# A four-layer graph attention kernel: the spread of w in two rounded passes, and the mean read in a PSUM bank

## The chip, the cores and the metric

The kernel runs on one core of a Trainium2 chip. Times are device microseconds of one execution on that core; the number that counts is the median of several runs.

## The reference, cut to what matters

Four graph attention layers run over x (8192 nodes, 128 features) and one adjacency matrix adj (8192 x 8192, int32). Each layer makes a score s of the receiving node and t of the sending node, a softmax over the neighbours, the weighted sum of the features, adds x and normalises.

```python
e = leaky_relu((Wh @ a1)[:, None] + (Wh @ a2)[None, :], negative_slope=alpha)
attention = softmax(where(adj > 0, e, NEG), axis=1)
x = layernorm(x + attention @ Wh)       # layer 3: x + elu(attention @ Wh)
```

Layer 0 has no W, layer 1 has no leaky_relu (so s falls out of its softmax), layers 2 and 3 have both. A node without neighbours gets the mean over all nodes.

## The kernel before

The kernel never makes a softmax row by row. With leaky_relu the weight of a pair is the larger of two products of exponentials, so a tile of weights is max(w of the row, c of the column) times the adjacency bit. Here w is an exponential of s, one number per receiving node, and c and v are exponentials of t, one number per sending node; v is multiplied into the features (y).

Each layer runs over S = 16 superblocks of 512 receiving nodes (TILES = 4 tiles of 128). A superblock has PARTS = 4 parts m of CHUNKS = 8 pairs of chunks, so NC = 32 chunk pairs c; each chunk is 128 sending nodes. For each chunk, `step` (VectorE, line 940) builds a 128 x 512 tile of weights out of the row w, the column c and the bits; for layer 1 (line 937) it only converts the bits. In layer 0 a pair goes straight to TensorE (line 720). In layers 2 and 3 the first chunk of a pair (`full`) is multiplied in float32 (line 764). The second one (`split`) is rounded by ScalarE to a high part (`split_hi`, line 589), GpSimd subtracts that to get the low part (`split_lo`, line 345), and TensorE multiplies three times with rounded operands (lines 771, 772, 774). The buffers are rings of RING = 8, so VectorE can be eight pairs ahead of TensorE.

The row w. ScalarE (`make_diag`, line 472) writes four 128 x 128 diagonals (line 487), each the identity scaled by the column of w of one tile. TensorE (`spread_w`, line 663) multiplies a matrix of ones by them, which puts w of 512 nodes on every partition. In layer 0 ScalarE copies the result out of PSUM (`keep_w`, `w_rows`); in layers 2 and 3 `step` reads it in banks 6 and 7. In layer 0 this is done for superblock s + 1 while s runs: w by ScalarE in part 1, after the mask copies and before the normalisation; the spread by TensorE at the end of part 2. In layers 2 and 3 the diagonals come after the high part of chunk pair 3, the spread after chunk pair 6. For superblock 0 of a layer all this stands in `between`.

The mean. In `between`, GpSimd's sums of all rows of X go to TensorE, which makes the mean (times W) in bank 0. ScalarE copies it to `mean` in SBUF (line 522), and TensorE waits for that copy before the layer starts. `tail` (VectorE) reads it per superblock: after `flag`, `den` and `rinv` it makes G for four tiles (line 968: mean x flag + X; in layer 3 line 972: mean x flag), then Z out of the natural sums in PSUM (line 976), then the moments. In layers 0 to 2 the products for the scores of the next layer follow in part 3 (line 820, two SBUF operands). The tail of superblock s - 1 runs in part 1 of superblock s, between the steps.

The order on GpSimd. In `between` it makes the maximum of the scores over the partitions (line 382); then come the low values of y (`low_values`), in layer 0 sums of X (line 330) and the products for y (line 393), and `zero_sums`. In layers 0 and 1 it then runs, per superblock, `norm` (lines 321, 323) and `add_new` (line 330, the sum over the new rows); in layers 2 and 3 these stand between the subtractions of line 345. ScalarE's normalisation (line 550) waits for `norm`, and `add_new` waits for ScalarE. SP only moves adjacency tiles and masks.

Of the kernel before, what the change touches and what calls it, by code (L numbers as in the profile page):

```python
# [6 lines left out]
P = 128  # L7
D = 128
TILES = 4
W = TILES * P  # L10
# [8 lines left out]
SLOPE = [0.01, None, 0.2, 0.2]  # L19
# [6 lines left out]
ALU = mybir.AluOpType  # L26
ACT = mybir.ActivationFunctionType
AX = mybir.AxisListType
F32 = mybir.dt.float32
# [17 lines left out]
def gat4(nc, x, adj, a0, w1, b1, a1, w2, b2, a2, w3, a3, out):  # L47
    N = x.shape[0]
    NB = N // P
# [6 lines left out]
    with ExitStack() as ctx:  # L56
        def sb(name, shape, dt, stack=ctx):
            return stack.enter_context(nc.sbuf_tensor(name, shape, dt))

        def sem(name):  # L60
            return ctx.enter_context(nc.semaphore(name))

        X = sb("X", [P, NB, D], F32)
        w_rows = sb("w_rows", [P, 2, W], F32)
        mask = sb("mask", [P, PARTS, TILES * PCOLS], U8)
        ident = sb("ident", [P, P], F32)
        ones = sb("ones", [P, P], F32)
# [10 lines left out]
        scores = sb("scores", [P, NB, 2], F32)  # L78
        tcol = sb("tcol", [P, NB], F32)
        wcol = sb("wcol", [P, NB], F32)  # L80
        w_diag = sb("w_diag", [P, TILES, P], F32)
        tpart = sb("tpart", [P, 1], F32)
        tmax = sb("tmax", [P, 1], F32)
        sbias = sb("sbias", [P, 1], F32)
# [22 lines left out]

        with ExitStack() as stack:
            pair = sb("pair", [P, RING, 2, W], F32, stack)
            y = sb("y", [P, NB, VC], F32, stack)  # L110

            arows[0] = sb("arows0", [P, 2, D], F32, stack)
            avec = sb("avec", [P, 2, P], F32, stack)
            WT = sb("WT", [P, D], F32, stack)
            bcols = sb("bcols", [P, P], F32, stack)
            adj_in = sb("adj_in", [P, TILES, PCOLS], I32, stack)
            bytes_in = sb("bytes_in", [P, TILES, PCOLS], U8, stack)
# [78 lines left out]
        s_scored = sem("s_scored")  # L196
        w_asked = sem("w_asked")
        w_made = sem("w_made")
        diag_made = sem("diag_made")
        w_spread = sem("w_spread")  # L200
        w_kept = sem("w_kept")
# [20 lines left out]

        NAT = ps[:, 2:4, :].rearrange("p k (t e) -> p (k t) e", t=2)
        X_SUM = ps[:, 3, 0:1]
        MEAN_BANK = 0
        HAS_S = (0, 2, 3)
        s_before = {l: sum(S for k in HAS_S if k < l) for l in range(LAYERS)}

# [80 lines left out]
        def _(pool):  # L309
# [8 lines left out]
            def norm(l, s):  # L318
# [3 lines left out]
                pool.wait_ge(rstd_made, l * S + s + 1)  # L322
                nc.gpsimd.tensor_tensor(shift[:, :], minus[:, :], rstd[:, :], ALU.mult).then_inc(norm_ready, 1)  # L323

            def add_x(l, s, rows):

                n = (l + 1) * S + s

                pool.wait_ge(x_added, n) if not (isinstance(n, int) and n == 0) else None
                nc.gpsimd.tensor_tensor(xsums[:, :, :], xsums[:, :, :], rows, ALU.add).then_inc(x_added, 1)  # L330
# [49 lines left out]
            for l in range(LAYERS):  # L380
                pool.wait_ge(tpart_made, l + 1)
                nc.gpsimd.partition_all_reduce(tmax[:, :], tpart[:, :], P, RMAX).then_inc(tmax_made, 1)
                if l:
                    for q in range(S if l == 1 else AHEAD):
                        low_values(l, q)
                if l == 0:
                    for q in range(S // 2, S):
                        add_input(q)
                    for m in range(1, PARTS):

                        pool.wait_ge(exps_made, 1)
                        b = slice(PB * m, PB * (m + 1))
                        nc.gpsimd.tensor_tensor(
                            y[:, b, 0:D], X[:, b, :],
                            vcol[:, b].rearrange("p (q a) -> p q a", a=1).broadcast_to([P, PB, D]),
                            ALU.mult).then_inc(y0_more, 1)
                if l < LAYERS - 1:
                    zero_sums(l)
                if l < 2:
# [12 lines left out]
        def _(act):  # L412
# [59 lines left out]
            def make_diag(l, s):  # L472

                n = w_count(l, s)
                if l == 0:
                    w = wcol[:, bass.ds(TILES * s, TILES)]
                    act.wait_ge(w_asked, s + 1)

                    act.sem_inc(act_waited, 1)
                    nc.scalar.activation(w, w, ACT.Exp, scale=1.0 - SLOPE[l]).then_inc(w_made, 1)  # L480
                    act.wait_ge(w_made, s + 1)
                if not (isinstance(n, int) and n == 0):

                    act.wait_ge(w_spread, n)
                act.sem_inc(act_waited, 1)
                for t in range(TILES):
                    last = nc.scalar.activation(w_diag[:, t, :], ident[:, :], ACT.Identity,
                                                scale=wcol[:, bass.ds(TILES * s + t, 1)])
                last.then_inc(diag_made, 1)

            def keep_w(l, s):
# [8 lines left out]
            def between(l):  # L500
                if l:

                    act.wait_ge(x_kept, 16 * (l * S + 1))
                act.wait_ge(exponents_made, l + 1)
                if l != 1:
                    nc.scalar.activation(ccol[:, :], ccol[:, :], ACT.Exp)
                    if l:
                        nc.scalar.activation(wcol[:, :], wcol[:, :], ACT.Exp, scale=1.0 - SLOPE[l])
                nc.scalar.activation(vcol[:, :], vcol[:, :], ACT.Exp).then_inc(exps_made, 1)
                act.wait_ge(exps_made, l + 1)  # L510
                if l in HAS_S:
# [9 lines left out]
                act.wait_ge(mean_summed, l + 1)  # L521
                nc.scalar.activation(mean[:, :], ps[:, MEAN_BANK, 0:D], ACT.Copy).then_inc(mean_kept, 1)
                if l == 0:
                    sign_piece(0, 1)
# [100 lines left out]
        def _(pe):  # L625
# [37 lines left out]
            def spread_w(l, s):  # L663

                n = w_count(l, s)
                pe.wait_ge(diag_made, n + 1)
                if l == 0 and not (isinstance(n, int) and n == 0):

                    pe.wait_ge(w_kept, n)
                pe.matmul(w_sums(l, s), ones[:, :], w_diag[:, :, :].rearrange("p t i -> p (t i)"),  # L670
                          start=True, stop=True).then_inc(w_spread, 1)

            def between(l):
                if l == 0:
# [9 lines left out]
                for t in range(TILES):  # L684
# [1 line left out]
                last.then_inc(x_summed, 1)  # L686

                pe.wait_ge(xrows_made, l + 1)
                of_mean = pe.matmul(ps[:, MEAN_BANK, 0:D], xrows[:, :], Wl[l][:, :] if l else ident[:, :],
                                    start=True, stop=l not in bias_rows)  # L690
                if l in bias_rows:
                    of_mean = pe.matmul(ps[:, MEAN_BANK, 0:D], ident[:, :], bias_rows[l][:, :],
                                        start=False, stop=True)
                of_mean.then_inc(mean_summed, 1)
                if l > 1:
# [1 line left out]
                if l == 0:  # L697

                    pe.wait_ge(y0_made, 2)
                pe.wait_ge(mean_kept, l + 1)  # L700

            def superblock0(s, slot, first, last):

# [97 lines left out]
        def _(dve):  # L801
            chain = Chain(dve, vec_step)
            nc.vector.memset(ones[:, :], 1.0).then_inc(fills_made, 1)
            nc.vector.memset(zeros[:, :], 0.0).then_inc(fills_made, 1)

            def compare_piece(s, m, t):
                g = s * PARTS + m
# [138 lines left out]
            def tail(l, s, slot, base):  # L946
# [11 lines left out]
                chain.then(nc.vector.tensor_tensor(den[:, :], got[:, :, D], flag[:, :], ALU.add))  # L958
                chain.then(nc.vector.reciprocal(rinv[:, :], den[:, :]))
                yield  # L960
                dve.wait_ge(mean_kept, l + 1)

                dve.wait_ge(scored, (l + 1) * S + (s if l < LAYERS - 1 else 0))
                if l == LAYERS - 1:
                    dve.wait_ge(x_new, l * S + s)
                for t in range(TILES):
                    if l < LAYERS - 1:
                        g = nc.vector.scalar_tensor_tensor(G[:, t, :], mean[:, :], flag[:, t:t + 1],  # L968
                                                           X[:, bass.ds(TILES * s + t, 1), :].rearrange("p a d -> p (a d)"),
                                                           ALU.mult, ALU.add)  # L970
                    else:
                        g = nc.vector.tensor_scalar(G[:, t, :], mean[:, :], flag[:, t:t + 1], None, ALU.mult)
                chain.then(g)
                yield
                for t in range(TILES):
# [94 lines left out]
```

## Time and profile before

| | |
|---|---|
| median of 3 runs | 3437.01 us (3436.67 to 3439.28) |
| profiled execution | 3441.41 us, of which the span is 3439.6 us |
| mean granted clock of TensorE | 0.98 |
| busy | TensorE 3253.3 us (95%), VectorE 3227.4 (94%), GpSimd 1539.4 (45%), ScalarE 1399.0 (41%) |
| layer 0 | from the first product at 65.5 us, superblocks of 66.5 us, at every second one some 72 |
| layer 1 | TensorE from 1183 us, superblocks of 29.9 us |
| layer 2 | from the first product at 1692.7 us, superblocks of 54.1 us |
| layer 3 | from the first product at 2580.0 us, superblocks of 52.9 us |

Matmuls are pipelined and their ends are modelled, so a matmul's row can be longer than the distance to the next one's start; the time that TensorE spends is read from starts. A float32 matmul stands as two rows. Idle time in brackets is the engine's time before the row, with what ended it; "issue" is time in which it waited for nothing that the profile shows. Short instructions of one line that follow each other are merged, with their count.

### The profile page before, as it was taken

What the parts mean: (1) busy time and instruction counts of PE and PEld (TensorE: products, weight loads), DVE (VectorE), ACT (ScalarE), POOL (GpSimd) and SP (SyncE); (2) the same over time, 40 slices, a digit from 0 to 9 for tenths busy, and PEclk for the clock granted to TensorE, in tenths of its full rate; (3) what the DMA queues carried; (4) which work ended last, traced back from release to release, by engine and by line L of the source; (5) the groups of instructions that cost most, each with busy time, mean ns of one, the idle gap of its engine ahead of it and who ended that gap; (6) DMA issues with size and microseconds to landing.
All of it is one profiled execution on the core that took longest, in us unless ns stands there. A gap on an engine that the chain in (4) does not pass through costs nothing.

```text
span 3439.6 us, 57264 instructions
## 1 busy us (share of the span) xinstructions
PE 3253.3 (95%) x16957; PEld 2458.8 (71%) x16957; DVE 3227.4 (94%) x6665; ACT 1399.0 (41%) x2191; POOL 1539.4 (45%) x1282
## 2 busy tenths in 40 slices
PE   3999999999999799999799999999979999999998
PEld 3999999999999678888565555555545555555555
DVE  8998899989989799999899999999989999999998
ACT  2554454455545410000344444444436444444443
POOL 3000000000000211111487777878768877777776
PEclk8999999999999899999899999999989999999999
DMA  6887788877878334444222222222212222222220
GB/s 240 319 332 290 307 315 319 316 295 297 333 294 324 120 141 156 144 148 152 92 77 90 79 80 78 91 80 89 79 68 77 89 79 78 96 85 76 91 79 31
DMA packets 87531, 561.13 MB, mean 163 GB/s; under 512 B 10384, under 2 KB 11536, under 8 KB 21776
## 3 DMA queue, kind: packets, MB, share of 16 engines
q1 hardware_dynamic: 75840, 541.10, 42.0%
q10 hardware_dynamic: 11472, 17.44, 1.4%
q8 instruction: 97, 1.59, 0.2%
q14 instruction: 122, 1.00, 0.1%
HBM read 474.62 MB, written 71.30 MB: 159 GB/s over the span
## 4 chain that ended last, share of the span: by engine, by line
PE 48%; issue 18%; POOL 18%; DVE 12%; ACT 2%; DVEq 0%; POOLq 0%; ACTq 0%; DMA 0%
PE ps L720 17%; POOL split_lo L345 16%; PE ps L758 13%; PE ps L764 8%; DVE pair L940 4%; PE ps L774 3%; PE ps L772 2%; PE ps L771 2%; PE ps L638 2%; DVE split L940 1%; DVE bytes_in L812 1%; POOL xsums L330 1%; POOL rstd L321 1%; DVE bits_r L937 1%; DVE G L968 1%
## 5 line engine op out<-in xcount | busy, mean ns | idle before, releaser
L345 POOL TENSOR_TENSOR split_lo<-split,split_hi 128x512 fp32r<-128x512 f32 x1024 | 1290.6, 1288 | 334.2 <-ACT split_hi L589 331.7
L764 PE MATMUL ps<-full,y_full 128*128 128x512 f32 x2048 | 1047.6, 593 | 3.5 <-DVE full L940 3.5
L720 PE MATMUL ps<-y,pair 128*128 128x129 f32 x8192 | 973.4, 277 | 13.7 <-DVE pair L940 13.7
L720 PEld LDWEIGHTS ps<-y,pair 128*128 128x128 f32 x8192 | 948.8, 193 | 25.9 <-DVE pair L940 18.4
L589 ACT ACTIVATE split_hi<-split 128x512 fp32r<-128x512 f32 x1024 | 625.5, 628 | 826.6 <-DVE split L940 784.5
L771 PE MATMUL ps<-split_hi,y_split_r 128*128 128x512 f32 x1024 | 811.8, 793 | 0.0
L940 DVE SCALAR_TENSOR_TENSOR full<-ps,ccol,mask 128x512 f32<-128x512 f32 x1024 | 761.8, 744 | 22.4 <-PE ps L764 0.9
L940 DVE SCALAR_TENSOR_TENSOR split<-ps,ccol,mask 128x512 f32<-128x512 f32 x1024 | 759.8, 742 | 0.0
L940 DVE SCALAR_TENSOR_TENSOR pair<-w_rows,ccol,mask 128x512 f32<-128x512 f32 x1024 | 719.5, 759 | 3.5
L321 POOL TENSOR_TENSOR rstd<-spread,power 128x4 f32<-128x4 f32 x64 | 75.8, 1184 | 1343.4 <-DVE minus L1002 1343.4
L758 PE MATMUL ps<-bits_r,y_r 128*128 128x512 f32 x2048 | 472.1, 391 | 10.0 <-issue 6.2
L764 PEld LDWEIGHTS ps<-full,y_full 128*128 128x128 f32 x2048 | 383.9, 189 | 100.5 <-issue 20.7
L758 PEld LDWEIGHTS ps<-bits_r,y_r 128*128 128x128 f32 x2048 | 384.4, 189 | 91.6 <-issue 6.4
L452 ACT ACTIVATE mask<-ps 128x1024 uint16<-128x1024 uint16 x256 | 261.7, 1023 | 456.8 <-PE ps L638 455.8
L774 PE MATMUL ps<-split_lo,y_split_r 128*128 128x512 f32 x1024 | 419.8, 410 | 24.3 <-POOL split_lo L345 23.0
L772 PE MATMUL ps<-split_hi,y_split_r 128*128 128x512 f32 x1024 | 406.4, 397 | 0.0
L937 DVE CAST bits_r<-mask 128x512 fp32r<-128x512 uint8 x1024 | 387.2, 448 | 13.4 <-PE ps L758 5.6
L771 PEld LDWEIGHTS ps<-split_hi,y_split_r 128*128 128x128 f32 x1024 | 193.9, 189 | 251.9 <-issue 195.8
L772 PEld LDWEIGHTS ps<-split_hi,y_split_r 128*128 128x128 f32 x1024 | 194.7, 190 | 242.1 <-issue 241.8
L812 DVE TENSOR_SCALAR bytes_in<-adj_in 128x2048 uint8<-128x2048 int32 x192 | 234.5, 1222 | 77.3 <-ACT mask L452 72.4
L774 PEld LDWEIGHTS ps<-split_lo,y_split_r 128*128 128x128 f32 x1024 | 192.2, 188 | 122.9 <-POOL split_lo L345 84.5
L550 ACT ACTIVATE Xnew<-Z,shift,rstd 128x128 f32<-128x128 f32 x256 | 105.0, 481 | 218.1 <-POOL shift L323 218.1
(104 smaller groups left out, 1764.9 us busy)
## 6 DMA issues: line engine op xcount, KB each, us to landing
adj_in<-in_adj_dram SPq DMA_DIRECT2D x256, 1024.0 KB, 6.8
mask<-mask_scratch SPq DMA_DIRECT2D x192, 1024.0 KB, 4.8
mask_scratch<-mask SPq DMA_DIRECT2D x64, 1024.0 KB, 4.2
X<-Xnew ACTq DMA_DIRECT2D x48, 256.0 KB, 4.1
X<-in_x_dram SPq DMA_DIRECT2D x4, 1024.0 KB, 11.4
out_dram<-Xnew ACTq DMA_DIRECT2D x16, 256.0 KB, 2.0
arows<-in_L_gnn_a_dram ACTq DMA_DIRECT2D x1, 128.0 KB, 6.0
W<-in_L_gnn_W_fc_dram ACTq DMA_DIRECT2D x1, 64.0 KB, 10.0
```

Source lines behind the costliest of these rows:

```text
L345: nc.gpsimd.tensor_tensor(split_lo[:, c % RING, :], split[:, c % RING, :], split_hi[:, c % RING, :].bitcast(F32), ALU.subtract).then_inc(l ...
L452: nc.scalar.activation(halves[:, m, t, :], ps[:, 4 + t, :].bitcast(U16), ACT.Copy)\
L589: nc.scalar.activation(split_hi[:, c % RING, :], split[:, c % RING, :], ACT.Copy)\
L720: mm = pe.matmul(sums0(slot)[:, t, 0:VC], pair[:, c % RING, b, t * P:(t + 1) * P], y[:, PB * m + 2 * c + b, :], start=False, stop=end and ...
L758: mm = pe.matmul(to, y1_r[:, 2 * c + b, part, :], bits_r[:, c % RING, b, :], start=opens and b + part == 0, stop=ends and b + part == 2, s ...
L764: pe.matmul(to, y_full[:, c, :], full[:, c % RING, :], start=opens, stop=False, skip_group_check=True).then_inc(full_free, 1)
L771: pe.matmul(to, y_split_r[:, c, 0, :], high, start=False, stop=False, skip_group_check=True)
L772: pe.matmul(to, y_split_r[:, c, 1, :], high, start=False, stop=False, skip_group_check=True)
L774: pe.matmul(to, y_split_r[:, c, 0, :], low, start=False, stop=ends, skip_group_check=True).then_inc(split_free, 1)
L812: nc.vector.tensor_scalar(bytes_in[:, t, :], adj_in[:, t, :], 0.0, None, ALU.is_gt)\
L937: done = nc.vector.tensor_copy(weights, bits)
L940: done = nc.vector.scalar_tensor_tensor(weights, rows.rearrange("p (t i) -> p t i", t=TILES), ccol[:, bass.ds(PB * m + c * 2 + b, 1)], bit ...
```

## The change

The diagonals become `w_diag[P, 2, TILES, P]` with rounded (float32r) numbers. ScalarE rounds w to `w_high`, GpSimd subtracts it from w (`low_w`), and ScalarE writes eight diagonals, four of the high and four of the low half. TensorE multiplies rounded ones by both, two passes that add up in one bank. In layer 0 `low_w` runs per superblock, ahead of `norm`; in layers 2 and 3 once for all 64 columns, right after the maximum over partitions. The mean of layers 1 to 3 stays in PSUM, in bank 4, and `tail` reads it there; ScalarE's copy and TensorE's wait for it remain in layer 0 alone. `w_rows` moves into the memory that layer 0 alone uses.

```diff
+            def low_w(n, columns):
+                pool.wait_ge(w_high_made, n + 1)
+                nc.gpsimd.tensor_tensor(w_low[:, columns], wcol[:, columns], w_high[:, columns].bitcast(F32),
+                                        ALU.subtract).then_inc(w_low_made, 1)
...
                 nc.gpsimd.partition_all_reduce(tmax[:, :], tpart[:, :], P, RMAX).then_inc(tmax_made, 1)
+                if l == 0:
+                    low_w(0, slice(0, TILES))
+                elif l > 1:
+                    low_w(S + l - 2, slice(0, NB))
...
+                    with pool.Fori(0, S - 2) as s:
+                        low_w(s + 2, bass.ds(TILES * (s + 2), TILES))
+                        norm(l, s)
+                        add_new(l, s)
...
+                    nc.scalar.activation(w_high[:, bass.ds(TILES * s, TILES)], w, ACT.Copy).then_inc(w_high_made, 1)
...
                 for t in range(TILES):
-                    last = nc.scalar.activation(w_diag[:, t, :], ident[:, :], ACT.Identity,
-                                                scale=wcol[:, bass.ds(TILES * s + t, 1)])
+                    nc.scalar.activation(w_diag[:, 0, t, :], ident[:, :], ACT.Identity,
+                                         scale=wcol[:, bass.ds(TILES * s + t, 1)])
+                act.wait_ge(w_low_made, s + 1 if l == 0 else S + l - 1)
+                act.sem_inc(act_waited, 1)
+                for t in range(TILES):
+                    last = nc.scalar.activation(w_diag[:, 1, t, :], ident[:, :], ACT.Identity,
+                                                scale=w_low[:, bass.ds(TILES * s + t, 1)])
                 last.then_inc(diag_made, 1)
...
-                        nc.scalar.activation(wcol[:, :], wcol[:, :], ACT.Exp, scale=1.0 - SLOPE[l])
+                        nc.scalar.activation(wcol[:, :], wcol[:, :], ACT.Exp, scale=1.0 - SLOPE[l])\
+                            .then_inc(w_made, 1)
+                        act.wait_ge(w_made, S + l - 1)
+                        nc.scalar.activation(w_high[:, :], wcol[:, :], ACT.Copy).then_inc(w_high_made, 1)
...
-                pe.matmul(w_sums(l, s), ones[:, :], w_diag[:, :, :].rearrange("p t i -> p (t i)"),
-                          start=True, stop=True).then_inc(w_spread, 1)
+                for part in range(2):
+                    last = pe.matmul(w_sums(l, s), ones_r[:, :],
+                                     w_diag[:, part, :, :].rearrange("p t i -> p (t i)"),
+                                     start=part == 0, stop=part == 1)
+                last.then_inc(w_spread, 1)
...
-                pe.wait_ge(mean_kept, l + 1)
+                    pe.wait_ge(mean_kept, 1)
...
-                dve.wait_ge(mean_kept, l + 1)
+                dve.wait_ge(mean_summed if l else mean_kept, l + 1)
...
-                        g = nc.vector.scalar_tensor_tensor(G[:, t, :], mean[:, :], flag[:, t:t + 1],
+                        g = nc.vector.scalar_tensor_tensor(G[:, t, :], mean_of(l), flag[:, t:t + 1],
...
-                        g = nc.vector.tensor_scalar(G[:, t, :], mean[:, :], flag[:, t:t + 1], None, ALU.mult)
+                        g = nc.vector.tensor_scalar(G[:, t, :], mean_of(l), flag[:, t:t + 1], None, ALU.mult)
```

## Rows read from the trace of the kernel before

**Rows 1.** Stretches: start:end, length, then busy us of PE, PEld, DVE, ACT, POOL

```profile
2024.36:2078.48 54.12, 53.11 (x172) 30.84 (x171) 53.53 (x102) 22.96 (x41) 42.92 (x36) 1.00 0.23 83
2849.02:2901.90 52.88, 52.23 (x172) 31.16 (x170) 51.91 (x91) 22.95 (x43) 41.17 (x35) 1.00 0.23 84
176.90:243.40 66.50, 65.79 (x583) 64.84 (x582) 63.34 (x115) 35.06 (x34) 3.27 (x3) 1.00 0.84 320
```

**Rows 2.** Timeline of PE in a layer 3 superblock: start us, us, instruction

```profile
2847.28 1.05 PE L740 MATMUL ps<-Wnat,aggr 128*128 128x129 f32 x8
2848.17 1.02 PE L764 MATMUL ps<-full,y_full 128*128 128x512 f32 x2
...
2849.73 1.02 PE L764 MATMUL ps<-full,y_full 128*128 128x512 f32 x2
...
2855.95 1.02 PE L670 MATMUL ps<-w_diag,ones 128*128 128x512 f32 x2
2856.80 1.02 PE L764 MATMUL ps<-full,y_full 128*128 128x512 f32 x2
```

**Rows 3.** Timelines in layer 0, and one wait of its 100 to 1100 us

```profile
306.00 1.64 ACT L550 ACTIVATE Xnew<-Z,shift,rstd 128x128 f32<-128x128 f32 x4
...
307.80 2.11 POOL L330 TENSOR_TENSOR xsums<-xsums,Xnew 128x512 f32<-128x512 f32 x1 [7.01 <-ACT Xnew L550]
...
308.69 9.05 DVE L940 SCALAR_TENSOR_TENSOR pair<-w_rows,ccol,mask 128x512 f32<-128x512 f32 x12
...
311.17 2.05 PE L720 MATMUL ps<-y,pair 128*128 128x129 f32 x16 [0.96 <-DVE pair L940]
...
PE ps L720 <- DVE pair L940: 12.9, 14, 1.0
```

**Rows 4.** Timeline of DVE: a steady tail of layer 2, and its last tail

```profile
2026.37 2.59 DVE L968 SCALAR_TENSOR_TENSOR G<-mean,flag,X 128x128 f32<-128x128 f32 x4
...
2558.85 1.14 DVE L968 SCALAR_TENSOR_TENSOR G<-mean,flag,X 128x128 f32<-128x128 f32 x4
```

**Rows 5.** Groups by line, layers 2 and 3: count | busy us, mean ns

```profile
L968 DVE SCALAR_TENSOR_TENSOR G<-mean,flag,X 128x128 f32<-128x128 f32 x60 | 40.7, 736 | 0.0
L976 DVE SCALAR_TENSOR_TENSOR Z<-ps,rinv,G 128x128 f32<-128x128 f32 x60 | 16.8, 343 | 0.0
...
L972 DVE TENSOR_SCALAR G<-mean,flag 128x128 f32<-128x128 f32 x60 | 68.6, 1202 | 0.0
```

**Rows 6.** Timelines of POOL and DVE at the start of the kernel

```profile
41.00 11.47 POOL L330 TENSOR_TENSOR xsums<-xsums,X 128x512 f32<-128x512 f32 x8 [6.98 <-issue]
52.42 10.88 POOL L393 TENSOR_TENSOR y<-X,vcol 128x2048 f32<-128x2048 f32 x3
...
42.62 0.28 DVE L853 COPY WT<-ps 128x128 f32<-128x128 f32 x1
...
42.82 1.47 DVE L855 TENSOR_SCALAR avec<-ones,acol 128x128 f32<-128x128 f32 x2
```

**Rows 7.** Timelines of POOL, ACT, PE and DVE at the start of layer 2

```profile
1686.03 0.38 POOL L382 PARTITION_ALL_REDUCE tmax<-tpart  x1 [5.93 <-issue]
1693.24 0.72 POOL L357 TENSOR_TENSOR y_split_r<-y_split_raw,y_split_r 128x256 fp32r<-128x256 f32 x1 [6.83 <-issue]
...
1688.43 1.28 ACT L487 ACTIVATE w_diag<-ident,wcol 128x128 f32<-128x128 f32 x4 [0.15 <-ACT vcol L509]
...
1689.76 2.07 PE L670 MATMUL ps<-w_diag,ones 128*128 128x512 f32 x2 [0.46 <-ACT w_diag L487]
...
1692.71 0.74 DVE L940 SCALAR_TENSOR_TENSOR full<-ps,ccol,mask 128x512 f32<-128x512 f32 x1
```

**Rows 8.** Timeline of POOL from the border of a layer 3 superblock

```profile
2845.60 11.18 POOL L345 TENSOR_TENSOR split_lo<-split,split_hi 128x512 fp32r<-128x512 f32 x9 [4.44 <-ACT split_hi L589]
```

**Rows 9.** PE at the turn of the layer 0 loop: timeline, and waits in total

```profile
270.40 0.61 PE L709 MATMUL ps<-zeros 128*128 128x258 bf16 x2 [2.98 <-issue]
...
PE ps L709 <- issue: 19.9, 6, 3.7
```

More of the change, by code:

```diff
@@ L63, in gat4 @@
         X = sb("X", [P, NB, D], F32)
-        w_rows = sb("w_rows", [P, 2, W], F32)
         mask = sb("mask", [P, PARTS, TILES * PCOLS], U8)
@@ L80, in gat4 @@
         wcol = sb("wcol", [P, NB], F32)
-        w_diag = sb("w_diag", [P, TILES, P], F32)
+        w_diag = sb("w_diag", [P, 2, TILES, P], F32R)
+        w_high = sb("w_high", [P, NB], F32R)
+        w_low = sb("w_low", [P, NB], F32)
+        ones_r = sb("ones_r", [P, P], F32R)
         tpart = sb("tpart", [P, 1], F32)
@@ L109, in gat4 @@
             pair = sb("pair", [P, RING, 2, W], F32, stack)
+            w_rows = sb("w_rows", [P, 2, W], F32, stack)
             y = sb("y", [P, NB, VC], F32, stack)
@@ L198, in gat4 @@
         w_made = sem("w_made")
+        w_high_made = sem("w_high_made")
+        w_low_made = sem("w_low_made")
+        ones_cast = sem("ones_cast")
         diag_made = sem("diag_made")
@@ L224, in gat4, with mean_bank, mean_of @@
         X_SUM = ps[:, 3, 0:1]
-        MEAN_BANK = 0
+        def mean_bank(l):
+            return 4 if l else 0
+        def mean_of(l):
+            return ps[:, mean_bank(l), 0:D] if l else mean[:, :]
         HAS_S = (0, 2, 3)
@@ L398, in _ @@
                     zero_sums(l)
-                if l < 2:
+                if l == 0:
+                    low_w(1, slice(TILES, 2 * TILES))
+                    with pool.Fori(0, S - 2) as s:
+                        low_w(s + 2, bass.ds(TILES * (s + 2), TILES))
+                        norm(l, s)
+                        add_new(l, s)
+                    for s in (S - 2, S - 1):
+                        norm(l, s)
+                        add_new(l, s)
+                elif l == 1:
                     with pool.Fori(0, S) as s:
@@ L520, in between @@
                         keep_piece(0, 0, t)
-                act.wait_ge(mean_summed, l + 1)
-                nc.scalar.activation(mean[:, :], ps[:, MEAN_BANK, 0:D], ACT.Copy).then_inc(mean_kept, 1)
                 if l == 0:
+                    act.wait_ge(mean_summed, 1)
+                    nc.scalar.activation(mean[:, :], ps[:, mean_bank(0), 0:D], ACT.Copy).then_inc(mean_kept, 1)
                     sign_piece(0, 1)
@@ L669, in spread_w @@
                     pe.wait_ge(w_kept, n)
-                pe.matmul(w_sums(l, s), ones[:, :], w_diag[:, :, :].rearrange("p t i -> p (t i)"),
-                          start=True, stop=True).then_inc(w_spread, 1)
+                if isinstance(n, int) and n == 0:
+                    pe.wait_ge(ones_cast, 1)
+                for part in range(2):
[3 more added lines that the diff above has]
+                last.then_inc(w_spread, 1)
             def between(l):
@@ L688, in between @@
                 pe.wait_ge(xrows_made, l + 1)
-                of_mean = pe.matmul(ps[:, MEAN_BANK, 0:D], xrows[:, :], Wl[l][:, :] if l else ident[:, :],
+                if l == 1:
+                    pe.wait_ge(piece_kept, TILES * PARTS * S)
+                of_mean = pe.matmul(ps[:, mean_bank(l), 0:D], xrows[:, :], Wl[l][:, :] if l else ident[:, :],
                                     start=True, stop=l not in bias_rows)
                 if l in bias_rows:
-                    of_mean = pe.matmul(ps[:, MEAN_BANK, 0:D], ident[:, :], bias_rows[l][:, :],
+                    of_mean = pe.matmul(ps[:, mean_bank(l), 0:D], ident[:, :], bias_rows[l][:, :],
                                         start=False, stop=True)
@@ L804, in _ @@
             nc.vector.memset(zeros[:, :], 0.0).then_inc(fills_made, 1)
+            dve.wait_ge(fills_made, 1)
+            nc.vector.tensor_copy(ones_r[:, :], ones[:, :]).then_inc(ones_cast, 1)
             def compare_piece(s, m, t):
```

## The prediction

> **What bounds the kernel now.** I read the kernel by superblock, first the busy times of one superblock in each layer, then the order of time around the places that the change touches. In layer 2 VectorE is busy 53.53 of 54.12 us, in layer 3 51.91 of 52.88 [rows 1]; the rest are the short gaps between instructions that depend on each other, and I find no wait of VectorE in these superblocks. TensorE looks as busy, but its ends are modelled, so I count starts: one chunk pair takes 2849.73 - 2848.17 = 1.56 us, the natural sums 0.89, the spread of w 0.85 [rows 2]. 32 chunk pairs and these two make 32 x 1.56 + 0.89 + 0.85 = 51.6 us. So VectorE sets both layers, and TensorE stands 2.5 us behind it in layer 2 and 1.3 us in layer 3. In layer 0 it is the other way: VectorE is busy 63.34 of 66.50 us, and what TensorE waits for there is once per superblock the products of chunk pair 2 of part 2 (0.96 us, 12.9 us in 14 times) [rows 1, 3]. Layer 1 has no w and TensorE never lacks work there; its mean read stays on an engine with time to spare, so I count nothing for it.
>
> **The mean in a PSUM bank, layer 2.** While GpSimd is still subtracting, the four instructions for G cost 2.59 us; in the last tail, with GpSimd idle, the same four cost 1.14 [rows 4]. Over the layer one G instruction has a mean of 736 ns [rows 5]. So the excess is waiting for GpSimd's instruction to end, not work. Its mark is two operands in SBUF (mean and X). The instruction for Z has the form that G gets, one operand in PSUM and one in SBUF, and its mean is 343 ns [rows 5]. At the start of the kernel copies out of PSUM take 0.28 us while GpSimd adds without a pause from 41.00 on, and the VectorE instructions from SBUF right behind take 1.47 us for two [rows 6]. I take 1.14 us for four G instructions out of PSUM: 2.59 - 1.14 = 1.45 us saved in each steady superblock. VectorE is the bound and 1.45 is less than the 2.5 us to TensorE, so all of it counts: 14 x 1.45 = 20.3 us (the tail of the first superblock I leave out, since that one runs behind GpSimd). Bounds: nothing, if the wait moves to the score products (below), and 2.9 x 14 = 41 us, where TensorE with its shorter spread takes over.
>
> The Trainium skill (VectorE: DVE Perf Modes, "The TRN2 errata") gives an instruction from PSUM a fixed 120 cycles and one from SBUF 58, which would speak against this read. Worked out from it, as an estimate, each G would cost 65 ns more and layer 2 some 3.6 us more. The rows show no such difference between Z and an undisturbed G [rows 4, 5], so the sum goes without it.
>
> **The mean, layer 3.** G there is a product with a flag alone, from SBUF, of 1202 ns mean [rows 5], that is some 4.6 us a superblock. Out of PSUM I price four at 4 x 0.28 = 1.1 us by the copies in [rows 6]; 3.5 us leave VectorE, 52.9 - 3.5 = 49.4 us. TensorE now ends last: 51.6 less what the spread saves (0.38, next part) is 51.2 us. So a superblock goes from 52.88 to 51.2, and 14 of them give 14 x 1.68 = 23.5 us; the other 1.8 us turn into a wait of VectorE for a free ring slot. Bounds 10 us (TensorE keeps its present stalls, part of them at the superblock's border) to 25 us.
>
> **The spread in two rounded passes.** A chunk pair is one float32 matmul and three rounded ones: (1.56 - 0.85) / 3 = 0.237 us for a rounded pass [rows 2]. Two are 0.47 in place of 0.85, 0.38 us less. In layer 0, where TensorE is the bound, 15 x 0.38 = 5.7 us (0 to 6). In layer 2 it is hidden behind VectorE, in layer 3 it stands in the 51.2 above.
>
> **What it adds on ScalarE and GpSimd.** Each superblock of layers 0, 2 and 3 gets four more diagonals on ScalarE, 1.28 us [rows 7]; layer 0 a small copy too (0.2) and a small subtraction on GpSimd. In layers 2 and 3 the four stand ahead of the high part of chunk pair 4. At that time GpSimd works through nine subtractions without a pause, from 2845.60 to 2856.78 [rows 8], so ScalarE is ahead of it and a delay of 1.2 us costs at most some tenths: I take 0, and 0 to 1.2 us a superblock as bounds. The wait for the low half is over there long before; GpSimd makes it once for the whole layer.
>
> In layer 0 GpSimd now waits for the high half ahead of the norm, and behind that wait stand norm and the sum over the new rows; behind ScalarE's wait stand its normalisation and the mask copies. ScalarE is busy 35 of 66.5 us [rows 1], so the mask copies catch up. But the normalisation, now at 306.00, moves by 1.5 us, and with it GpSimd's sum, now at 307.80, to about 309.3. Today that sum (2.11 us) holds up the first of the two products of chunk pair 2, from 308.69 on, and that is the 0.96 us wait of TensorE at 311.17 [rows 3]. The second product starts at 309.35. If the sum comes after it, TensorE's wait is gone, and chunk pair 3 has more time; if before, it stays. Bounds: 13 us saved to 14 us lost (a second product hit). I take 8 us saved.
>
> **The starts of the layers.** After the maximum over partitions (1686.03) GpSimd does nothing before 1693.24, though its operand was there [rows 7]. The new subtraction for the low half of w queues right there, and now w hangs on it: 1693.24 + 0.3 (64 columns, from the 0.72 us of 256) + 1.28 (low diagonals) + 1.0 (two passes where four took 2.07 at the low clock) + 0.3 for the hand-overs = 1696.1. Today VectorE begins its first product at 1692.71, when it has made y. 3.4 us later, in layers 2 and 3: 7 us lost (4 to 9). ScalarE's high values of y queue behind the same wait and are late too, and the added diagonals meet a first superblock in which ScalarE has y to make: 1 us each, 2 in all (0 to 3). In layer 0 GpSimd is back at 41.00 [rows 6]; w, and with it TensorE's constants, come some 4 us later. But VectorE's products of the constants go through only between GpSimd's three products for y, which end at 63.3 [rows 6], and GpSimd is later by the one small subtraction: 0.5 us lost (0 to 4). ScalarE's copy of the mean (and TensorE's wait for it) is off no path, since TensorE waits for y longer. The copy of the ones lies under the first loads.
>
> The Trainium skill (GPSIMD Engine Reference, "Instruction dispatch") says that the first call of a freshly loaded GpSimd routine pays some 6 us for loading. If that were a matter of the first call alone, the 7 us would be near 0. The trace has the gap again late in the kernel [rows 7], so the sum keeps it.
>
> **Sum.** -5.7 - 8 + 0.5 (layer 0), -20.3 + 3.5 + 1 (layer 2), -23.5 + 3.5 + 1 (layer 3) = -48 us. The profiled execution took 3441.4 us, 4.4 over the median of the runs, 3437.0; I subtract from the median: 3389 us.
>
> **Rivals.** (a) Layer 2 gains little: the score products of Xnew, two operands in SBUF, meet GpSimd's subtractions as G does, and GpSimd's backlog could move there by the time that VectorE saves. Against it: GpSimd is idle inside the tail, between G and the scores, so it should arrive there as today. Time 3389 + 17 = 3406. (b) The reverse: the scores meet GpSimd less and TensorE becomes the bound in layer 2 too, 54.1 - 51.2 = 2.9 us a superblock: 3389 - 20 = 3369. (c) The change does not do what it says: the read out of PSUM waits for GpSimd just the same. Then layers 2 and 3 keep their times, the starts cost 9 us, layer 0 gains 13: 3433, no difference. Against it stand the copies at the start and the large products, which read w out of PSUM beside GpSimd without a wait. (d) Slower: loop code. TensorE stands still for 2.98 us at the turn of its layer 0 loop, 19.9 us in 6 times, for no reason that the profile shows [rows 9]. ScalarE's and GpSimd's loop bodies grow. Were ScalarE to pay 3 us at each of its 28 turns in layers 2 and 3, TensorE, which eats within a few chunk pairs of ScalarE, would lose most of it: 28 x 3 = 84 us, 3389 + 84 = 3473; it turns the sign from 1.7 us a turn on. Against it: these loops show no such stop today, their bodies are much shorter than that of TensorE in layer 0, and TensorE's own grow by nothing (a float32 matmul already counts as two).
>
> **How the numbers follow.** Forecast 0.66, (a) 0.13, (b) 0.09, (c) 0.06, (d) 0.06. The bounds of layer 0's wait and of the starts spread the forecast over about 3372 to 3402; with (a) and (b) the range is 3367 to 3410. About 0.2%, 7 us, is what a measurement of this kernel can tell from no change: faster 0.88 (forecast, a, b), same 0.06 (c), slower 0.06 (d).
>
> **What would show it.** G at about 1.1 us for four in both layers, with GpSimd busy beside it; superblocks of 52.7 us in layer 2 with VectorE full, of 51.2 us in layer 3 with VectorE waiting for TensorE; two matmuls of 0.24 us a start for the spread; the first product of layers 2 and 3 some 3.5 us later behind the maximum; in layer 0 no wait of TensorE for chunk pair 2. Wrong would be: G still near 2.6 us, longer score products in layer 2, ScalarE's high parts late after the diagonals, or a TensorE wait for the low part at each superblock's start.

## The result and the profile after

The changed kernel takes 3386.2 us (median of 4 runs, 3384.2 to 3390.7) against 3436.8 for the kernel before on the same chip: a ratio of 0.985, 95% interval [0.984, 0.987], 51 us less. The profiled execution spans 3384.8 us, 54.8 less than that of before.

One superblock each of layers 2, 3 and 0, with the columns of [rows 1] (start:end, length, busy us of PE, PEld, DVE, ACT, POOL); from here on, line numbers (L872) are those of the kernel that ran:

```profile
2054.50:2107.27 52.77, 51.97 (x172) 31.08 (x171) 52.18 (x103) 23.97 (x45) 42.98 (x36) 1.00 0.23 85
2863.02:2914.26 51.24, 51.24 (x172) 31.33 (x170) 50.28 (x90) 24.19 (x47) 41.61 (x35) 1.00 0.25 87
184.21:249.65 65.44, 65.44 (x584) 64.92 (x582) 63.32 (x115) 37.33 (x40) 11.96 (x4) 1.00 0.84 327
```

Layer 2 lost 1.35 us a superblock, layer 3 lost 1.64, and in layers 3 and 0 TensorE is now busy from border to border. GpSimd's busy time in layer 0 grew from 3.27 to 11.96 us; its sum over the new rows takes 7.4 us there in place of 1.4, beside VectorE's products, and `norm` and the new subtraction make up the rest. Nobody waits for the sum; what ScalarE waits for is `norm` (below).

VectorE's instructions in the tails and score products, from 1735 us (the first tail of layer 2) to the end of the kernel, by shape (count | busy us, mean ns):

```profile
L872 DVE SCALAR_TENSOR_TENSOR Z<-Xnew,arows 128x128 f32<-128x128 f32 x64 | 51.2, 800 | 0.0
L872 DVE SCALAR_TENSOR_TENSOR G<-Xnew,arows 128x128 f32<-128x128 f32 x64 | 48.3, 755 | 3.1 <-ACT Xnew L592 3.1
L1028 DVE SCALAR_TENSOR_TENSOR Z<-ps,rinv,G 128x128 f32<-128x128 f32 x128 | 35.8, 344 | 0.1
...
L1036 DVE TENSOR_SCALAR Z<-Z 128x512 f32<-128x512 f32 x16 | 23.0, 1438 | 0.0
L1024 DVE TENSOR_SCALAR G<-ps,flag 128x128 f32<-128x128 f32 x64 | 17.9, 344 | 0.0
L1020 DVE SCALAR_TENSOR_TENSOR G<-ps,flag,X 128x128 f32<-128x128 f32 x64 | 17.9, 343 | 0.0
...
L1035 DVE TENSOR_SCALAR G<-Z 128x512 f32<-128x512 f32 x16 | 16.9, 1054 | 0.0
```

Both forms of G, 736 and 1202 ns before [rows 5], now take 343 and 344 ns, as Z does. The two instructions of the activation in layer 3 (L1035, L1036), which read and write SBUF alone, have means above 1 us; their counterparts of before (L983, L984) took 0.42 us each.

The spread of w in layer 3, timeline of PE (start us, us, instruction):

```profile
2817.19 1.02 PE L814 MATMUL ps<-full,y_full 128*128 128x512 f32 x2
...
2818.76 0.62 PE L715 MATMUL ps<-w_diag,ones_r 128*128 128x512 f32 x2
2819.21 1.02 PE L814 MATMUL ps<-full,y_full 128*128 128x512 f32 x2
```

From start to start it takes 2819.21 - 2818.76 = 0.45 us, where it took 0.85 [rows 2]; the chunk pair ahead of it has its 1.57.

The start of layer 2, timelines of POOL, ACT, PE and DVE:

```profile
1666.11 0.38 POOL L401 PARTITION_ALL_REDUCE tmax<-tpart  x1 [6.21 <-issue]
1673.25 0.31 POOL L341 TENSOR_TENSOR w_low<-wcol,w_high 128x64 f32<-128x64 f32 x1 [6.76 <-issue]
...
1673.68 1.28 ACT L526 ACTIVATE w_diag<-ident,w_low 128x128 fp32r<-128x128 f32 x4 [3.60 <-POOL w_low L341]
...
1675.01 1.22 PE L715 MATMUL ps<-w_diag,ones_r 128*128 128x512 f32 x2 [5.62 <-ACT w_diag L526]
...
1676.27 0.75 DVE L992 SCALAR_TENSOR_TENSOR full<-ps,ccol,mask 128x512 f32<-128x512 f32 x1 [3.11 <-PE ps L715]
```

The first product stands 10.16 us behind the maximum, 3.48 more than in [rows 7], and the chain of waits is GpSimd, ScalarE, TensorE, VectorE.

TensorE's waits from 100 to 1095 us, in layer 0 (total, times, longest):

```profile
PE ps L759 <- issue: 19.3, 6, 3.4
```

This is the only row. The 12.9 us for VectorE's products in [rows 3] are gone; the loop's turn is as it was [rows 9].

The order around the normalisation of a layer 0 superblock, timelines of POOL and ACT:

```profile
304.27 1.17 POOL L341 TENSOR_TENSOR w_low<-wcol,w_high  x1 [57.40 <-ACT w_high L514]
305.39 2.49 POOL L334 TENSOR_TENSOR rstd<-spread,power 128x4 f32<-128x4 f32 x1
307.96 0.60 POOL L336 TENSOR_TENSOR shift<-minus,rstd 128x4 f32<-128x4 f32 x1
310.65 7.41 POOL L349 TENSOR_TENSOR xsums<-xsums,Xnew 128x512 f32<-128x512 f32 x1 [2.09 <-ACT Xnew L592]
...
308.76 1.65 ACT L592 ACTIVATE Xnew<-Z,shift,rstd 128x128 f32<-128x128 f32 x4 [1.85 <-POOL shift L336]
```

Its flag (the superblock's first tail instruction on VectorE) is at 285.39. In the kernel before, the same superblock (flag at 286.33) has `norm` far sooner:

```profile
298.83 1.45 POOL L321 TENSOR_TENSOR rstd<-spread,power 128x4 f32<-128x4 f32 x1 [63.23 <-DVE minus L1002]
300.36 0.43 POOL L323 TENSOR_TENSOR shift<-minus,rstd 128x4 f32<-128x4 f32 x1
```

Between the flags the stages differ from before by: layer 0 -21.8 us, layer 2 -20.1, layer 3 -23.3, the way from layer 1 to 2 +4.2, from 2 to 3 +4.6, up to the first flag +1.4, layer 1 and the rest +0.3. The sum is -54.7; the spans differ by 54.8.

### The profile page after: what moved, and what is told of

Same layout as the page of the kernel before. It is cut to its first block, busy times and chain, and to the rows that moved or that the text cites. A ratio compares the mean times of both kernels' runs of the same rounds, so it can differ in the third digit from the quotient of the medians.

```text
span 3384.8 us, 57744 instructions
## 1 busy us (share of the span) xinstructions
PE 3212.6 (95%) x16957; PEld 2459.6 (73%) x16957; DVE 3180.8 (94%) x6666; ACT 1453.8 (43%) x2398; POOL 1676.5 (50%) x1300
## 4 chain that ended last, share of the span: by engine, by line
PE 69%; POOL 17%; issue 10%; DVE 4%; ACT 1%; POOLq 0%; DMA 0%; DVEq 0%; ACTq 0%
PE ps L770 27%; POOL split_lo L364 15%; PE ps L808 13%; PE ps L814 13%; PE ps L824 4%; PE ps L822 4%; PE ps L821 3%; PE ps L680 3%; PE ps L790 1%; DVE Z L872 1%; DVE bits_r L989 1%; POOL xsums L349 1%; POOL rstd L334 1%; PE ps L715 1%; DVE pair L992 0%
## 5 line engine op out<-in xcount | busy, mean ns | idle before, releaser
L824 PE MATMUL ps<-split_lo,y_split_r 128*128 128x512 f32 x1024 | 411.8, 402 | 11.3 <-POOL split_lo L364 10.9
L341 POOL TENSOR_TENSOR w_low<-wcol,w_high (+2 forms) x18 | 15.7, 872 | 811.5 <-ACT w_high L514 790.6
L334 POOL TENSOR_TENSOR rstd<-spread,power 128x4 f32<-128x4 f32 x64 | 91.2, 1425 | 467.3 <-DVE minus L1054 467.3
```

Source lines behind the costliest of these rows:

```text
L824: pe.matmul(to, y_split_r[:, c, 0, :], low, start=False, stop=ends, skip_group_check=True).then_inc(split_free, 1)
```

## The experiments

Every kernel was timed beside the kernel before on its own chip; the ratios are against that.

**The mean alone.** The kernel before, with the mean in bank 4 and the float32 spread kept.

```diff
-        MEAN_BANK = 0
+        def mean_bank(l):
+            return 4 if l else 0
...
-                        g = nc.vector.scalar_tensor_tensor(G[:, t, :], mean[:, :], flag[:, t:t + 1],
+                        g = nc.vector.scalar_tensor_tensor(G[:, t, :], mean_of(l), flag[:, t:t + 1],
```

> The kernel before with the mean of layers 1 to 3 read in bank 4, the spread of w still one float32 matmul. Theory (the waiting for GpSimd in G is what layers 2 and 3 gave back, TensorE is next in layer 3): superblocks of 52.7 us in layer 2, of 51.6 us in layer 3, where TensorE keeps its 0.85 us spread; layer 0 and the layers' starts as before; about 3437 - 20 - 18 = 3399 us. Rival (in layer 3 of the changed kernel it is VectorE together with GpSimd, not TensorE, that sets 51.24 us): layer 3 at 51.24 us here too, about 3394 us.

Measured 3397.1 us, ratio 0.989 [0.987, 0.990]. One superblock of layer 3 and one of layer 2, columns as above:

```profile
2918.54:2970.20 51.66, 51.66 (x171) 31.44 (x170) 50.69 (x90) 23.11 (x43) 41.54 (x35) 1.00 0.25 86
2061.68:2114.33 52.65, 52.34 (x172) 31.20 (x171) 52.06 (x102) 22.95 (x41) 42.89 (x36) 1.00 0.24 85
```

Layer 3 stands at 51.66, the prediction's count of TensorE's starts with the float32 spread (51.6), and at 51.24 with the short one: the 0.4 between them is the spread. That is the theory, not the rival. So TensorE bounds layer 3 once the mean is out of the way. Layer 2, at 52.65, is no slower than in the whole change (52.77), so there the spread gives nothing.

**The spread alone.** The changed kernel, with the mean copied to SBUF and read there as before.

```diff
-            return 4 if l else 0
+            return 0
...
-            return ps[:, mean_bank(l), 0:D] if l else mean[:, :]
+            return mean[:, :]
```

> The changed kernel with the mean copied to SBUF and read there again, so the two rounded passes alone. Theory: superblocks of layers 2 and 3 stay at 54.1 and 52.9 us, their starts are 3.5 us later each, layer 0 is 22 us shorter (as in the changed kernel) and starts 1.4 us later: 3437 - 22 + 1 + 7 = about 3423 us. Rival (the shorter spread also gives time in layers 2 and 3): 0.4 us a superblock there, about 3411 us.

Measured 3447.2 us, ratio 1.0025 [1.0015, 1.0036]: both theories miss by over 20 us, and on the other side. The superblocks of layers 2 and 3, and G in layer 2:

```profile
2073.73:2128.55 54.82, 53.04 (x172) 30.79 (x171) 54.23 (x102) 23.96 (x45) 42.89 (x36) 1.00 0.22 81
2962.09:3015.14 53.05, 51.98 (x172) 31.15 (x170) 52.08 (x90) 24.02 (x47) 41.23 (x35) 1.00 0.24 84
```

```profile
L1017 DVE SCALAR_TENSOR_TENSOR G<-mean,flag,X 128x128 f32<-128x128 f32 x56 | 46.9, 895 | 0.0
```

Layer 2 is 0.70 us a superblock slower than before and layer 3 0.17, 11 us over both between their flags. Four G instructions take 4 x 895 = 3.6 us in layer 2, 0.6 more than at 739 ns, their mean before over the same 56. Layer 0 gained 12.6 us between its flags, and the ways between the layers lost 4.0 and 5.4. A new theory for layers 2 and 3: the four added diagonals hold ScalarE back, GpSimd's subtractions come later and lie longer beside G.

**Four idle diagonals in layers 2 and 3**, to test that, on the kernel before.

```diff
...
+                if l > 1 and not (isinstance(n, int) and n == 0):
+                    for k in range(4):
+                        nc.scalar.activation(w_idle[:, k % W_IDLE, :], ident[:, :], ACT.Identity,
+                                             scale=wcol[:, bass.ds(TILES * s + k, 1)])
                 for t in range(TILES):
```

> The kernel before, with four idle diagonals (written in bfloat16 to a tile that nobody reads) ahead of the four real ones in each superblock of layers 2 and 3 but the first, and nothing else of the change. Theory for the loss of the run with the spread alone: there the mean of one of the four instructions for G in layer 2 rose from 739 to 895 ns, because ScalarE's high parts and with them GpSimd's subtractions come later and lie longer beside VectorE's tail. Then this kernel shows the same: superblocks of 54.8 us in layer 2 (54.12 before) and 53.1 in layer 3 (52.90), 14 x 0.68 + 14 x 0.18 = 12 us more, about 3449 us. Rival: the loss comes from the starts of the layers and from TensorE being early with the shorter spread, the diagonals cost nothing: 3437.

Measured 3450.3 us, ratio 1.0036 [1.0022, 1.0049]. Between the flags layer 2 has 54.72 to 54.85 us a steady superblock and layer 3 53.06 to 53.13. GpSimd around the border of a layer 2 superblock (flag at 2080.26), and the mean of G:

```profile
2072.94 3.76 POOL L347 TENSOR_TENSOR split_lo<-split,split_hi 128x512 fp32r<-128x512 f32 x3 [1.11 <-ACT split_hi L595]
2077.36 7.66 POOL L347 TENSOR_TENSOR split_lo<-split,split_hi 128x512 fp32r<-128x512 f32 x6 [0.66 <-ACT split_hi L595]
```

```profile
L974 DVE SCALAR_TENSOR_TENSOR G<-mean,flag,X 128x128 f32<-128x128 f32 x56 | 46.3, 886 | 0.0
```

In the kernel before (flag at 2078.48) the same stretch reads:

```profile
2071.16 9.96 POOL L345 TENSOR_TENSOR split_lo<-split,split_hi 128x512 fp32r<-128x512 f32 x8 [1.11 <-ACT split_hi L589]
2081.31 1.34 POOL L345 TENSOR_TENSOR split_lo<-split,split_hi 128x512 fp32r<-128x512 f32 x1 [0.20 <-ACT split_hi L589]
```

Before, GpSimd's run of nine ends 2082.65 - 2078.48 = 4.17 us behind the flag. With the idle diagonals it waits 0.66 us for ScalarE inside the run and ends 2085.02 - 2080.26 = 4.76 behind it. VectorE's four for G begin 2.01 us behind the flag in both and end just behind that run, at 4.59 us before and at 5.18 here. In layer 3 the mean of G rose from 1202 to 1247 ns. The theory stands: the diagonals cost some 11 us, through G. In the whole change GpSimd pauses just as long (0.67 us), but G no longer waits for it, and layer 2 is only 0.1 us above the run with the mean alone.

**A later normalisation in layer 0**, with five and with twelve idle diagonals ahead of the real ones, on the kernel before. The diff is that with five; the other has 12 in place of the 5. In the changed kernel the normalisation, and behind it GpSimd's sum over the new rows, come later than VectorE's second product of chunk pair 2; here that alone is done.

```diff
...
+                if l == 0 and not (isinstance(n, int) and n == 0):
+                    for k in range(5):
+                        nc.scalar.activation(w_idle[:, k, :], ident[:, :], ACT.Identity,
+                                             scale=wcol[:, bass.ds(TILES * s, 1)])
                 for t in range(TILES):
```

> The kernel before with five more diagonals by ScalarE in layer 0, into a tile that nothing reads, ahead of the diagonals of superblocks 1 to 15, so that the normalisation and GpSimd's sum over the new rows come some 1.5 us later; nothing else is changed. Theory (the sum held up VectorE's products of chunk pair 2, and its later time is what took TensorE's wait away): TensorE's wait for the products falls from 12.9 us to under 3, layer 0's superblocks from 66.5 to about 65.6 us, 3437 - 11 = about 3426 us. Rival (the wait went because of the shorter spread or of the new order on GpSimd): the wait stays at about 13 us and the time at 3437 us.

Measured with five: 3435.5 us, ratio 0.9996 [0.9987, 1.0005], no difference. But the waits are not what they were: two superblocks of this kernel, timelines of POOL, DVE and PE, the first with its flag at 284.54 and the second at 420.86:

```profile
307.47 1.31 POOL L331 TENSOR_TENSOR xsums<-xsums,Xnew 128x512 f32<-128x512 f32 x1 [8.47 <-ACT Xnew L555]
...
307.57 1.76 DVE L945 SCALAR_TENSOR_TENSOR pair<-w_rows,ccol,mask 128x512 f32<-128x512 f32 x1
...
309.38 1.83 PE L725 MATMUL ps<-y,pair 128*128 128x129 f32 x14 [0.96 <-DVE pair L945]
...
443.89 1.86 POOL L331 TENSOR_TENSOR xsums<-xsums,Xnew 128x512 f32<-128x512 f32 x1 [8.57 <-ACT Xnew L555]
...
444.55 1.76 DVE L945 SCALAR_TENSOR_TENSOR pair<-w_rows,ccol,mask 128x512 f32<-128x512 f32 x1
...
444.68 2.05 PE L725 MATMUL ps<-y,pair 128*128 128x129 f32 x16
```

The products of a group begin 0.66 us apart, so the second one begins 23.03 us behind the flag in both. In each superblock shown, the sum holds up one product, which lasts 1.76 us in place of 0.74. In the first the sum begins at 22.93 and holds up the second product (307.57), the last of chunk pair 2: TensorE waits, and the superblock takes 66.47 us between flags. In the second it begins at 23.03 and holds up the third (444.55), the first of chunk pair 3: TensorE has no wait, and the superblock takes 65.57. Of the fourteen waits eight are left (7.6 us in all): where the sum began at 22.96 or sooner the wait stood, from 23.00 on it was gone. So five diagonals put the sum just on the edge, and of the 12.9 - 7.6 = 5.3 us saved in this execution the median shows no more than 4.5 (the end of its interval). Twelve put the sum beyond:

> The kernel before, with twelve idle diagonals (written to a tile that nobody reads) instead of five ahead of the four real ones in layer 0. In the run with five, GpSimd's sum over the new rows began 22.5 to 23.2 us after the flag; where it began at 23.00 or later, after VectorE's second product of chunk pair 2 (23.03), TensorE's wait was gone and the superblock took 65.5 us, where it began before that, the wait of 0.95 us stood and it took 66.47. Theory: the order of these two decides. Twelve diagonals put the normalisation some 3.6 us later than before (22.2 to 23.5 after the flag) and the sum at 24.0 or later in all superblocks, so all 14 waits go: 14 x 0.93 = 13 us, superblocks without a loop turn at 65.55, about 3424 us. Rival: the wait moves on to the next products that the sum now meets, superblocks stay at 66.47 and the time at 3437.

Measured with twelve: 3423.7 us, ratio 0.9959 [0.9945, 0.9973]. TensorE's waits from 100 to 1100 us:

```profile
PE ps L714 <- issue: 19.8, 6, 3.6
```

No wait for VectorE is left, and the superblocks without a loop turn take 65.46 us between flags where they took 66.47. Twelve diagonals that nobody needs make the kernel 14 us faster (9 to 19). The sum, now 23.9 to 26.1 us behind the flag, is stretched (to 7.65 us in one superblock), and nobody waits for it.

**The low half by VectorE at the layers' starts.** The changed kernel, with the subtraction of layers 0, 2 and 3's start on VectorE.

```diff
-                if l == 0:
-                    low_w(0, slice(0, TILES))
-                elif l > 1:
-                    low_w(S + l - 2, slice(0, NB))
...
+                    dve.wait_ge(w_high_made, S + l - 1)
+                    nc.vector.tensor_tensor(w_low[:, :], wcol[:, :], w_high[:, :].bitcast(F32), ALU.subtract)\
+                        .then_inc(w_low_made, 1)
```

> The changed kernel, with the low half of w at the start of layers 0, 2 and 3 subtracted by VectorE instead of GpSimd. Theory (w hangs on GpSimd, which takes nothing for 7 us after the maximum over partitions): the first product of layers 2 and 3 comes again 6.5 to 7 us after the maximum instead of 10.2, 3.3 us less in each, and layer 0 starts up to 1.4 us sooner: 7 to 8 us in all, about 3379 us. Rival (the eight diagonals of ScalarE and the spread at the low clock set the start): nothing, 3386 us.

Measured 3376.8 us, ratio 0.982 [0.981, 0.984], 9 us below the whole change. Timelines of POOL and DVE at the start of layer 2:

```profile
1668.45 0.38 POOL L401 PARTITION_ALL_REDUCE tmax<-tpart  x1 [6.12 <-issue]
...
1671.03 0.23 DVE L963 TENSOR_TENSOR w_low<-wcol,w_high 128x64 f32<-128x64 f32 x1 [0.58 <-ACT vcol L547]
...
1675.56 0.74 DVE L994 SCALAR_TENSOR_TENSOR full<-ps,ccol,mask 128x512 f32<-128x512 f32 x1
```

The first product is back at 7.11 us behind the maximum (10.16 in the changed kernel, 6.68 before). The first product of layer 0 stands at 65.65 us (66.90 and 65.48). So the price of the starts was GpSimd's idle time behind the maximum, as predicted.

**Score rows in PSUM.** The changed kernel, in which the rows that the score products of layer 3 multiply with are copied to a free PSUM bank at the end of layer 2's preparation and read there.

```diff
+                    if l == LAYERS - 1:
+                        a, b = ps[:, 5, h * D:(h + 1) * D], rows
...
-                        (G, Z)[h][:, t, :], rows, 1.0, arows[l][:, h, :], ALU.mult, ALU.mult,
+                        (G, Z)[h][:, t, :], a, 1.0, b, ALU.mult, ALU.mult,
```

> The changed kernel, with the two rows that the score products of layer 3 read (line 872, run in layer 2) copied to PSUM bank 5 once and read there. Theory (layer 2 is still set by VectorE waiting for GpSimd, now in these products of two SBUF operands; TensorE stands behind it at 51.2 us): the products fall from a mean of 0.79 us to about 0.35, layer 2's superblocks from 52.77 to 51.25 us with no stall of TensorE, 14 x 1.5 = 21 us, about 3365 us. Rival (the wait moves on to another instruction of VectorE and the superblock stays): 52 to 52.8 us, 3376 to 3386 us.

Measured 3366.1 us, ratio 0.980 [0.978, 0.981]. A superblock of layer 2, and VectorE's groups in that layer:

```profile
2037.97:2089.21 51.24, 51.24 (x171) 31.39 (x170) 50.32 (x102) 23.46 (x46) 42.41 (x36) 1.00 0.24 86
```

```profile
L1059 DVE TENSOR_SCALAR minus<-mv 128x4 f32<-128x4 f32 x14 | 18.4, 1314 | 0.0
L1058 DVE TENSOR_SCALAR spread<-mv 128x4 f32<-128x4 f32 x14 | 17.8, 1274 | 0.5
...
L875 DVE SCALAR_TENSOR_TENSOR Z<-ps,Xnew 128x128 f32<-128x128 f32 x56 | 15.5, 278 | 0.0
L875 DVE SCALAR_TENSOR_TENSOR G<-ps,Xnew 128x128 f32<-128x128 f32 x56 | 15.3, 273 | 0.0
```

Each score product falls from some 800 to 275 ns, and layer 2 comes down to the same 51.24 us as layer 3: TensorE's count. Eight products save 4.2 us, but only 1.5 reach the superblock, since TensorE is the bound from there on; part of the rest shows in two small SBUF instructions that now last 1.3 us (0.17 before).

**Both of these together**: the last two edits in one kernel.

> The changed kernel with both: the low half of w at the layers' starts by VectorE, and the score rows of layer 3 in a PSUM bank. If the two gains lie in different places they add up: 3386 - 7 - 21 = about 3358 us. If the starts are set by something else, 3365 us.

Measured 3359.9 us, ratio 0.977 [0.976, 0.979], 26 us below the changed kernel. It has the lowest median of all, though its interval touches that of the run with the score rows alone: layers 2 and 3 both at 51.24 us a superblock, the starts at 7.17 and 6.91 us.

## Why the prediction was right

The forecast was 3389, the time 3386. By its own steps:

- **The mean, layer 2.** 1.45 us a superblock were forecast; the run with the mean alone has 54.12 - 52.65 = 1.47, the whole change 1.35. The Trainium skill (SBUF — State Buffer, "SBUF: two separate sides") says that VectorE and GpSimd share one port pair under an exclusive lock, which a VectorE instruction needs that has two SBUF inputs or runs in a two-port mode. The trace agrees on the two inputs: G from SBUF 739 ns, from PSUM 343 beside the same subtractions. The 65 ns more for a PSUM operand, the estimate from the Trainium skill (VectorE: DVE Perf Modes, "The TRN2 errata"), did not show: four G take 1.12 us from PSUM and took 1.14 from SBUF with GpSimd idle [rows 4].
- **The mean, layer 3.** 52.88 to 51.2 was forecast, 51.24 came. Where the other 1.8 us go was forecast wrongly: "a wait of VectorE for a free ring slot". VectorE has no such wait; L1035 and L1036 last 1.1 and 1.4 us in place of 0.42 each, which is 1.7 us. Since TensorE is the bound, the place costs nothing. The mark that the prediction names, two operands in SBUF, does not cover layer 3: G there (1202 ns), L1035 and L1036 have one tensor operand each, in SBUF, and were held too.
- **The spread.** 0.38 us forecast, 0.45 against 0.85 measured, 0.40, and 0.4 in layer 3 by the run with the mean alone.
- **The added diagonals in layers 2 and 3** were taken at 0, "0 to 1.2 us a superblock". With the mean in PSUM that holds (0.1 in layer 2). The reason given, that GpSimd has a backlog and ScalarE is ahead of it, was read from layer 3 [rows 8]. In layer 2 GpSimd does pause for ScalarE, and what makes the delay harmless is that G no longer cares. Without the mean in PSUM it costs some 11 us. So the two edits are not a sum: -40 and +10 alone, -51 together.
- **Layer 0.** -13.7 was forecast, -21.8 stands in the two traces. That overstates it: the six intervals with a loop turn last 69.6 to 73.0 us within the one trace of before, and sum to 429.9 there, 422.6 in the run with the mean alone, whose layer 0 is the same, and 418.9 after. The seven intervals without a turn went from 66.47 to 65.07 each, which is 1.0 for the wait (65.46 in the run with twelve idle diagonals, where it alone is gone) and 0.4 for the spread. Fourteen such intervals make 14 x 1.4 = 19.6 us as an estimate, of which the wait is 13: the term of 8 us, taken between two ends, should have been the upper end. The run with twelve idle diagonals bears that out: the wait by itself is worth 14 us (9 to 19). The mechanism was the one named, the order of the sum and the second product. The normalisation moved by far more than the 1.5 us forecast: from 19.7 us behind the flag [rows 3] to 23.4. The diagonals are one part of that. The other is GpSimd: `norm`, which began 12.5 us behind the flag before, now stands behind the small subtraction, and so behind ScalarE's high half, and begins at 20.0. There the subtraction takes 1.17 us (0.19 at the start of the kernel) and `norm` 2.49 + 0.60 (1.45 + 0.43 before), beside VectorE's products, and ScalarE waits 1.85 us for them. That put the sum well past the edge, and in part it was luck: with five idle diagonals, which move the normalisation by about the 1.5 us forecast, eight of the fourteen waits stood.
- **The starts.** 3.4 us a layer were forecast, 3.5 came in layer 2, and 3.7 in layer 3 (10.18 against 6.48); with the "1 us each" for ScalarE 4.5 were forecast, and the ways between the layers are 4.2 and 4.6 us longer. The rule of the Trainium skill (GPSIMD Engine Reference, "Instruction dispatch"), by which the first call of a freshly loaded routine pays some 6 us, would have made this term near 0 if the first call alone paid; the gap stood (6.76 us in layer 2). In layer 0, 0.5 was forecast and 1.4 came, within the bounds: VectorE's third product of constants met GpSimd's products for y and lasted 6.66 us.

```profile
53.35 6.66 DVE L907 TENSOR_SCALAR avec<-ones,acol 128x128 f32<-128x128 f32 x2
...
60.11 1.19 PE L698 MATMUL ps<-WT,avec 128*128 128x128 f32 x4 [7.13 <-DVE avec L907]
```

- **The rivals.** (a) shows in traces only: the score products into G rose from 763 to 791 ns in layer 2, 0.1 us a superblock. (b) did not come by itself, but the run with the score rows in PSUM is exactly its 51.2 us. (c) falls with G at 343 ns. (d) falls too: in the steady superblocks of layers 2 and 3 no wait of ScalarE or GpSimd is one for "issue".

One thing is left open: how VectorE comes to wait for GpSimd just as long as TensorE needs, rather than for a ring slot. The rows at the border of a layer 3 superblock (flag at 2863.02) show a way, timelines of ACT, POOL and DVE:

```profile
2858.45 0.60 ACT L578 ACTIVATE aggr<-ps 128x512 f32 x1 [5.21 <-PE ps L824]
...
2859.64 14.27 POOL L364 TENSOR_TENSOR split_lo<-split,split_hi 128x512 fp32r<-128x512 f32 x11 [4.45 <-ACT split_hi L631]
...
2870.16 1.18 DVE L1035 TENSOR_SCALAR G<-Z 128x512 f32<-128x512 f32 x1
2871.26 1.51 DVE L1036 TENSOR_SCALAR Z<-Z 128x512 f32<-128x512 f32 x1
```

ScalarE waits 5.21 us for TensorE's sums before it makes the high parts for GpSimd; GpSimd's run of eleven starts behind that, and the two long instructions lie beside it. So TensorE's pace can reach VectorE through these two engines. The kernel before has the same wait (5.17 us) and a run of nine [rows 8], beside which its G is held. No run tests this.

## What to carry to other kernels

An instruction that lasts longer than its form costs alone can hide a wait that no list of waits shows, as the four for G did (2.59 us against 1.14). Find the engine whose instruction it ends with, and look for an operand that can stand elsewhere, before taking work away. And two edits that look independent should be run apart: here the one alone was a loss, because it pushed an engine off the critical path later into the stretch that the other edit makes harmless.

## What the runs showed beyond that

- Order at a shared resource can turn on some hundredths of a us. The sum at 22.96 us behind the flag held up a product that TensorE needed at once, for 0.95 us of its time; at 23.00 it held up the next one, for nothing; and idle work of 3.6 us a superblock on a third engine gained 14 us.
- A time saved on VectorE beside GpSimd comes back as longer instructions elsewhere on VectorE, not as idle time: the activation in layer 3 (0.42 to 1.1 and 1.4 us), the two small instructions in layer 2 (to 1.3 us). Its busy share stays at 98% in a layer that TensorE bounds.
- The turn of the layer 0 loop makes single intervals vary by 3 us, and their sum by 13 us among the runs with the changed loop (415.4 to 428.2), a quarter of this change's effect; stages are better compared by intervals without a turn.
